# Queries turned by DMA instead of by TensorE and VectorE, in a fused attention and expert kernel

## What was changed

The parts of q lie per head in 128 columns (high, low, high, zeros) instead of 64. VectorE writes the second copy of the high part, and GpSimd clears the zeros once. Eight DMA transposes a batch, two for each pair of key heads, issued from the queue of SyncE, write `a_qs`; they replace the transposes of TensorE and the copies out of PSUM. `a_qsrc` is held once and no longer twice, so the high part of a batch waits for the transposes of the batch before, and the steps at which the parts are made move a little. `a_tr` no longer serves the queries.

```diff
-        qsrc = sb("a_qsrc", [P, 2, 2, NH, 2 * D], F16)
+        qsrc = sb("a_qsrc", [P, 2, NH, P], F16)
...
+            def turn_q(b, j):
+
+                if j == 0:
+                    sp.wait_ge(n["q_low"], b * 2 + 2)
+                    sp.wait_ge(n["q_again"], b * 2 + 2)
+                at_least(sp, n["scores"], (b - 1) * 32 + 4 * (2 * j + 2))
+                settle(sp, sp_passed)
+                for c in range(2):
+                    to = QS[:, 2 * j:2 * j + 2, :].rearrange("p v (g c s) -> p (v g) c s", g=G, c=2)[:, :, c, :]
+                    sp.dma_start_transpose(to, qsrc[:, c, 8 * j:8 * j + 8, :].rearrange("p h d -> p (h d)"))\
+                        .then_inc(q_in[j], 16)
...
                 for k in range(8):
+                    if k in (0, 1, 3, 5) and on(i - 1):
+                        turn_q(i - 1, (k + 1) // 2)
                     if now and k == 0:
                         e = expert_of(1 - par)
                         load_w2(m, e)
...
                 if q == 0:
-                    pe.wait_ge(n["q_there"], b * 4 + (kv // 2 + 1))
+                    pe.wait_ge(q_in[kv // 2], b * 32 + 32)
                     pe.wait_ge(n["k_there"], b * 2 + 2)
...
-            def turn_q(i, k, par, fused):
...
-                for hp in range(4):
-                    for c in range(2):
-                        head = 8 * j + 2 * hp
-                        last = pe.transpose(TR[:, 2 * hp + c, :],
-                                            qsrc[:, 1 - par, c, head:head + 2, :].rearrange("p a b -> p (a b)"),
-                                            ident16[:, :])
-                last.then_inc(n["q_turned"], 1)
...
-            def high_q(b, par, c):
-                at_least(act, n["q_turned"], (b - 1) * 4)
+            def high_q(b, c):
+                if c == 0:
+                    for j in range(KV // 2):
+                        at_least(act, q_in[j], b * 32)
                 act.wait_ge(n["xn_done"], b * 2 + (c + 1))
-                act.activation(qsrc[:, par, c, :, 0:D], xin[:, c, :].rearrange("p (h d) -> p h d", d=D),
+                act.activation(qsrc[:, c, :, 0:D], xin[:, c, :].rearrange("p (h d) -> p h d", d=D),
                                ACT.Copy).then_inc(n["q_high"], 1)
...
                     if on(i) and k == 6:
-                        high_q(i, par, 1)
+                        high_q(i, 0)
...
-                    if on(i) and k == 5:
-                        high_q(i, par, 0)
+                    if on(i) and k == 6:
+                        high_q(i, 1)
...
-                    if k == 5 and on(i):
-                        low_q(i, par, 0)
-                    if k == 6 and on(i):
-                        low_q(i, par, 1)
+                    if k in (6, 7) and on(i):
+                        low_q(i, k - 6)
...
-            def q_out(i, k):
...
-                    for ab in range(2):
-                        for first, size, to in ((0, 2 * D, 0), (0, D, 2 * D)):
...
-                            last = dve.tensor_copy(dst, src)
-                    last.then_inc(n["q_there"], 1)
+            def high_q_again(b, c):
+                dve.wait_ge(n["q_high"], b * 2 + (c + 1))
+                dve.tensor_copy(qsrc[:, c, :, 2 * D:3 * D], qsrc[:, c, :, 0:D]).then_inc(n["q_again"], 1)
...
+                    if k == 7 and on(i):
+                        for c in range(2):
+                            high_q_again(i, c)
```

More of the change, by code:

```diff
@@ L464, in fuse @@
                      "ctx_max", "ctx_all", "ctx_chain", "k_high", "k_low", "escaled", "v_made",
-                     "q_turned", "q_there", "k_turned", "k_there", "max_scores", "maxed",
+                     "q_again", "k_turned", "k_there", "max_scores", "maxed",
                      "max_turned", "max_high", "max_low", "scores", "exps", "p_low", "pv", "vscaled",
@@ L481, in fuse @@
         w2_in = [sem(f"e_w2_in{m}") for m in range(IT)]
+        q_in = [sem(f"a_q_in{j}") for j in range(KV // 2)]
         x_turned = [sem("e_x_turned0"), sem("e_x_turned1")]
@@ L680, in _ @@
         def _(pe):
-            pe.wait_ge(filled, 3)
-            pe.wait_ge(rows_cleared, 3)
+            pe.wait_ge(filled, 4)
+            pe.wait_ge(rows_cleared, 2)
             def values(i, k, par):
@@ L761, in turn_x @@
                     pe.wait_ge(n["x_low"], b * 2 + 2)
[L762 to L767, removed]
+                if k == 0:
+                    pe.wait_ge(n["k_there"], i * 2 if on(i) else 2 * B)
+                at_least(pe, n["x2_there"], b * 4 + k)
                 for t in range(HT):
@@ L779, in turn_k @@
                     pe.wait_ge(n["k_there"], i * 2 + 1)
-                elif on(i - 1):
-                    pe.wait_ge(n["q_there"], (i - 1) * 4 + 4)
+                else:
+                    at_least(pe, n["k_there"], i * 2)
+                    at_least(pe, n["x2_there"], (i - 3) * 4)
                 for kv in range(KV):
@@ L902, in iteration @@
                     score(i, k, par, 0, fused)
-                    turn_q(i, k, par, fused)
                     experts(i, 8 * k, par, fused)
@@ L933, in _ @@
         def _(act):
-            act.wait_ge(filled, 3)
+            act.wait_ge(filled, 4)
             def exps(i, k, par, q, fused):
@@ L1097, in _ @@
             pool.memset(ones[:, :], 1.0).then_inc(filled, 1)
+            pool.memset(qsrc[:, :, :, 3 * D:P].rearrange("p c h d -> p (c h) d"), 0.0).then_inc(filled, 1)
             pool.memset(ksrc[:, :, :, 3 * D:3 * D + 2], 1.0).then_inc(filled, 1)
@@ L1155, in low_x, with low_q @@
                                    ALU.subtract).then_inc(n["x_low"], 1)
-            def low_q(b, par, c):
+            def low_q(b, c):
                 pool.wait_ge(n["q_high"], b * 2 + (c + 1))
-                pool.tensor_tensor(qsrc[:, par, c, :, D:2 * D], xin[:, c, :].rearrange("p (h d) -> p h d", d=D),
-                                   qsrc[:, par, c, :, 0:D], ALU.subtract).then_inc(n["q_low"], 1)
+                pool.tensor_tensor(qsrc[:, c, :, D:2 * D], xin[:, c, :].rearrange("p (h d) -> p h d", d=D),
+                                   qsrc[:, c, :, 0:D], ALU.subtract).then_inc(n["q_low"], 1)
             def copy_values(b, par):
@@ L1233, in _ @@
         def _(dve):
-            dve.memset(QS[96:P, :, :].rearrange("p b c -> p (b c)").bitcast(F32), 0.0).then_inc(rows_cleared, 1)
             dve.memset(KS[96:P, :, :, :].rearrange("p a b c -> p (a b c)").bitcast(F32), 0.0).then_inc(rows_cleared, 1)
-            dve.wait_ge(rows_cleared, 2)
+            dve.wait_ge(rows_cleared, 1)
             dve.memset(KS[96:98, :, :, :].rearrange("p a b c -> p (a b c)"), 1.0).then_inc(rows_cleared, 1)
@@ L1523, in iteration @@
                 for k in range(8):
-                    q_out(i, k)
                     if k == 1 and on(i - 3):
```

## The computation

```python
def _L0_xattn_ref(q, k, v):                 # q: layernorm(x); k, v: ctx_512
    qh = q.reshape(B, S, KV, G, D).transpose(0, 2, 3, 1, 4)
    kh = k.reshape(B, S, KV, D).transpose(0, 2, 1, 3)
    vh = v.reshape(B, S, KV, D).transpose(0, 2, 1, 3)
    scores = jnp.einsum('bkgsd,bktd->bkgst', qh, kh) / scale
    weights = jax.nn.softmax(scores, axis=-1)
    out = jnp.einsum('bkgst,bktd->bkgsd', weights, vh)
    return out.transpose(0, 3, 1, 2, 4).reshape(B, S, E)
...
x = x + _L0_xattn_ref(_layernorm(x), ctx_512, ctx_512)
x = x + _moe(_layernorm(x), router_w, w1, w2)    # top 2 of 8, silu(gate) * up, weighted sum
```

## Baseline

| What | Value |
|---|---|
| Median of 3 runs | 9257.11 us |
| The profiled execution's own time | 9260.69 us |
| Its span in the profile | 9258.9 us |
| TensorE (PE) busy | 8353.0 us, 90% |
| VectorE (DVE) busy | 5898.9 us, 64% |
| ScalarE (ACT) busy | 4554.3 us, 49% |
| GpSimd (POOL) busy | 3753.9 us, 41% |
| Mean granted TensorE clock | 0.943 |

### One profiled run, no edit

One profiled execution on the slowest core, in us unless ns is written; L12 is line 12 of the kernel. 1 busy time (PEld: TensorE's weight loads), 2 busy tenths in 40 slices (PEclk: granted clock), 3 DMA queues, 4 the chain that ended last, 5 costly groups with the idle time before them and its releaser, 6 DMA issues. The chain is left out here.

```text
span 9258.9 us, 210647 instructions
## 1 busy us (share of the span) xinstructions
PE 8353.0 (90%) x72068; PEld 4835.5 (52%) x72068; DVE 5898.9 (64%) x11625; ACT 4554.3 (49%) x7066; POOL 3753.9 (41%) x4974
## 2 busy tenths in 40 slices
PE   4466679999999999999999999999999999899999
PEld 3333345555555555555555555555555555477777
DVE  7889986666766666667666666666676665122222
ACT  3477665555555555555555555555555554111111
POOL 0056654444444444444444444444444444111111
PEclk7666679999999999999999999999999999899999
DMA  9953136655556666555556665556666656566665
GB/s 363 349 195 105 60 102 170 162 161 157 156 157 162 168 167 164 160 159 154 157 162 168 161 164 155 154 157 161 168 168 163 164 157 170 154 236 238 245 239 188
DMA packets 935124, 1620.14 MB, mean 175 GB/s; under 512 B 552456, under 2 KB 572936, under 8 KB 933904
## 3 DMA queue, kind: packets, MB, share of 16 engines
q1 hardware_dynamic: 840880, 1318.82, 46.1%
q0 software_dynamic: 93152, 287.65, 13.2%
HBM read 1103.63 MB, written 407.16 MB: 163 GB/s over the span
## 5 line engine op out<-in xcount | busy, mean ns | idle before, releaser
L859 PE MATMUL e_y<-e_xt,e_w 128*128 128x512 f16 x14520 | 3559.8, 383 | 28.3 <-DMA e_xt<-e_xg 14.9
L1176 POOL TENSOR_TENSOR a_pl<-a_p,a_ph 128x512 f16<-128x512 f32 x1024 | 1287.5, 1258 | 2628.8 <-ACT a_ph L950 2627.9
L949 ACT ACTIVATE a_p<-a_sc,a_escale 128x512 f32<-128x512 f32 x1882 | 1296.5, 689 | 1965.3 <-PE a_sc L716 1899.8
L1342 DVE TENSOR_REDUCE a_nmax<-a_mx 128x2 f32<-128x512 f32 x2048 | 1403.3, 687 | 1267.5 <-PE a_mx L733 1256.3
L859 PEld LDWEIGHTS e_y<-e_xt,e_w 128*128 128x128 f16 x14520 | 1381.4, 98 | 1432.2 <-issue 93.0
L885 PE MATMUL e_y<-e_w,e_yt 128*128 128x512 f16 x7480 | 1818.7, 379 | 29.2 <-DVE e_yt L1500 24.2
L950 ACT ACTIVATE a_ph<-a_sc,a_escale 128x512 f16<-128x512 f32 x1882 | 1287.8, 684 | 0.0
L885 PEld LDWEIGHTS e_y<-e_w,e_yt 128*128 128x128 f16 x7480 | 706.0, 97 | 787.9 <-DVE e_yt L1500 49.2
L733 PE MATMUL a_mx<-a_ks,a_qs 96*128 96x256 f16 x4096 | 848.2, 291 | 271.4 <-DVE a_nmax L1342 270.2
L716 PE MATMUL a_sc<-a_qs,a_ks 128*128 128x512 f16 x1882 | 745.0, 396 | 152.2 <-ACT a_ph L950 128.8
L1363 DVE TENSOR_TENSOR a_pl<-a_p,a_ph 128x512 f16<-128x512 f32 x1024 | 746.9, 729 | 127.9 <-ACT a_ph L950 127.9
(11 more groups left out here) (208 smaller groups left out, 10713.7 us busy)
## 6 DMA issues: line engine op xcount, KB each, us to landing
e_w<-w_parts SPq DMA_DIRECT2D x935, 512.0 KB, 3.5
h_w<-w_parts SPq DMA_DIRECT2D x425, 512.0 KB, 6.5
w_parts<-w_parts SPq DMA_DIRECT2D x136, 512.0 KB, 4.7
a_x<-in_x SPq DMA_DIRECT2D x64, 1024.0 KB, 6.2
a_xres<-in_x SPq DMA_DIRECT2D x64, 1024.0 KB, 6.5
out<-a_xres SPq DMA_DIRECT2D x64, 1024.0 KB, 8.0
xn_parts<-a_xhl SPq DMA_DIRECT2D x64, 1024.0 KB, 8.3
xn_parts<-e_xg SPq DMA_DIRECT2D x56, 1024.0 KB, 13.3
```

Source lines behind the costliest of these rows:

```text
L859: last = pe.matmul(Y[:, bank, :], w1r[:, t % RING, h, pw, :], xT[:, px, h, :], start=r == 0, stop=r == 3 * HT - 1)
L949: act.activation(PF[:, q, :], src, ACT.Exp, scale=escale[:, sp_:sp_ + 1])
L1176: pool.tensor_tensor(PL[:, kv % 2, q // 2, q % 2, :], PF[:, q, :], PH[:, kv % 2, q // 2, q % 2, :], ALU.subtract).then_inc(n["p_low"], 1)
L1342: dve.reduce_max(nmax[:, half, kv * G + 2 * gp:kv * G + 2 * gp + 2], MX[:, q % 2, :, :], AX.X, negate=True).then_inc(n["maxed"], 1)
```

## Expected

The prediction took TensorE to bound the mixed stretch and VectorE to be nearest to a bound in attention alone. It summed 94 + 55 - 15 to about 135 us saved: 9122 us, between 9030 and 9215, with chance 0.88 of faster.

## Measured

The edit hardly moved the run time (-0.23%).

The changed kernel takes 9238.73 us (median of 20 runs, 9225.77 to 9256.77) against 9260.06 us (9249.55 to 9270.31, 20 runs) of the kernel before on the same chip: ratio 0.9977, 95% interval 0.997 to 0.9984. It is faster by some 21 us, clear of noise but far from the 135 us that were forecast. The profiled execution has a span of 9243.4 us.

What follows compares the result with a forecast made beforehand.

Steps and rivals of the forecast that it cites:

- TensorE bounds the mixed stretch: From 1500 to 7800 us, attention with experts: TensorE busy 5876.56 of 6100 us at clock 0.99, VectorE 68%, ScalarE 55%.
- 94 us for the removal in the mixed stretch: Attention with experts: TensorE loses 32 transposes a batch, 1.8 us each batch, over 52 batches, all on the path.
- 15 us for new waits: Whole kernel: allowance subtracted from the gains for waits that the eight DMA transposes a batch might add.
- when each pair of transposes is issued and wanted: First pair issued near an iteration's end, wanted some 16 us later; later pairs have more; transposes land in 5.9 us.
- The strongest way to the other side: Transposes share queue and engines with weight loads and experts' transposes; TensorE waits 3 us more per batch than saved, 9410 us; slower 0.08.
- a share of the DMA engines of 0.75: DMA engines: share expected to rise from 0.60 to about 0.75 with the new transposes, which they can carry.
- 55 us in the attention-only stretch: Attention alone, VectorE nearest to a bound: 12 batches save VectorE about 115 us, of which half was estimated to get through.

## Looking back

### Why the prediction was wrong

**Main cause of the measured outcome.** Turning q by DMA won some 150 to 200 us in the mixed stretch, where attention and experts run together, and a change of steps that came with it took that back. With a single buffer for the parts of q, their making was moved later by a step. The load of the next x waits for the low part of q, and the 1 MB store of `out` stands behind that load in SyncE's queue. So 2 MB started together with GpSimd's scatter-add of expert rows, which then took 12.1 us and not 7.4; ScalarE waited for the buffer that the add reads, and TensorE waited for ScalarE, 272.2 us from 1700 to 7700 us against 77.7 before. With only the load of x moved behind the last transpose of the iteration, the changed kernel took 9029.94 us, 0.9762 of the kernel before (the change as made: 0.9977). With only the steps of the q parts moved in the kernel before, without any DMA transpose of q, it took 9406.9 us, 1.017, and the mixed stretch was 163 us longer. The changed kernel has the same steps, and its mixed stretch is 153 us shorter than that: the transposes by DMA won 153 us, the moved steps cost 163, and the stretch came out 9.8 us longer.

**The prediction said that TensorE bounds the mixed stretch: right.** It was busy for 5876.56 of 6100 us there, and a wait on it was time. That is why 5 to 6 us of waiting for ScalarE, once per iteration, weighed as much as all that the removed transposes brought.

**It counted 94 us for the removal in the mixed stretch: too small.** With the steps alike it was 153 us. With the load moved as well the stretch is 6467.7 us against 6673.1 before, 205 us less, of which some belongs to the late load: the wait for ScalarE is then 50.0 us, less than the 77.7 us before the change. The prediction counted only TensorE's own 1.8 us per batch. Left out was TensorE's wait for the maxima that VectorE takes: 90.8 us before, 65.3 with only the steps moved, none in the changed kernel, 24.8 with the load moved. That the copies of q held VectorE back there is read from the order in time and was not tried alone: ahead of a wait of 3.70 us, ended at 2950.10 us, VectorE did four copies of q in 2.79 us, then one set of maxima, and then a chain of small expert instructions, two of which took 2.48 and 2.83 us, before the maxima that were waited for. The chain is there without the copies too. With the 94 us, the smaller waits for the maxima (66 us), for ScalarE (28 us) and for the second expert products' input (17 us), less 52 us of new wait for the expert rows' transposes, these rows explain some 153 of the 205 us; the rest is not assigned.

**It allowed 15 us for new waits: the step that failed.** The prediction looked at when each pair of transposes is issued and wanted, and there it was right: they land in 3.3 us, and TensorE has no wait for them from 1700 to 7700 us. It did not ask who else waits for the parts of q. The diff shows the low parts moving from steps 5 and 6 to 6 and 7; the load of x has a wait on the last of them, and in an ordered queue that wait holds the store too. The new waits cost 163 us in place of 15. After the change the trace has SyncE's queue waiting 169.0 us for the low part of q between 1700 and 7700 us, 175.6 us with only the steps moved, and none with the load moved. The Trainium skill, in "DMA: Bandwidth & Descriptors", section "Anatomy of one DMA — SWDGE (gpsimd) path", says that DMA engines wait for no semaphore and that the wait is on the issuing sequencer before dispatch. The trace agrees: the store was issued 0.76 us after the load it stood behind (4018.82, 4019.58), and with the load moved it went out before the low part of q had begun (3930.10, 3930.33). The same page of the Trainium skill, under "Issuing engines are not separate DMA queues", says that DMAs of the sync and gpsimd engines run on the same 16 DMA engines and interleave; the 12.1 us of GpSimd's add beside SyncE's 2 MB agree with it.

**The strongest way to the other side was 3 us more of waiting per batch than is saved, from sharing queue and engines: near in size, wrong in cause.** With the 1.8 us saved that is 4.8 us of new waits per batch; the loss was near 215 us over 52 batches of the mixed stretch, 4.1 us each. Its 9410 us did not come, as the removal brought more than 1.8 us. And the loss was not from the new transposes: with all of them kept and the DMA share at 0.72 it went away when one load moved.

**It expected a share of the DMA engines of 0.75: near,** 0.71, though the prediction gives no sum for it. It was not the share that counted but what started in the same microsecond.

**It counted 55 us in the attention-only stretch: 25 us as made.** The stretch ended at 1305.2 and not 1330.5 us. From 460 to 1280 us TensorE's wait for VectorE's maxima fell as hoped, from 167.7 to 100.1 us, but its wait for ScalarE rose from 36.8 to 93.5 us, and that for the two rows of maxima, which come by DMA, from 12.8 to 74.3 us. In each of the first six iterations SyncE's queue writes 9 or 10 MB of zeros, and a pair of q transposes that waits for scores now held these writes back until just ahead of the rows; with the zeros issued one step earlier the stretch ended another 25.3 us sooner. But moving the q parts alone, in the kernel before, shortened it by 23.8 us too. So how much of it is due to VectorE's relief stays open. Open is also whether the load or the store does more harm to the add; they were not tried apart.

### What to carry to other kernels

When a change moves the making of a buffer, list every wait on its semaphore, the DMA queues' first, and whatever stands behind those waits in the same queue: a transfer is delayed by the wait of its neighbour. Where a small gain is measured for a large piece of removed work, read the waits of the bounding engine by releaser before and after, and follow the grown one back to a time at which two transfers began together. Moving one issue in the queue is a cheap test of it.

### What the runs showed of the hardware

In the changed kernel a wait of TensorE cost more than its length. The stall from 4027.5 to 4033.5 us is followed by a stretch at half the clock, 1.2 of 2.4 GHz (the DMA share of so short a window can come out above 1):

```profile
core 0: us, PE busy (x) PEld busy (x) DVE busy (x) ACT busy (x) POOL busy (x), PEclk, DMA share, GB/s
4020.00:4027.50 7.50, 7.50 (x82) 4.11 (x79) 2.71 (x5) 1.83 (x3) 1.95 (x3) 1.00 0.93 282
4027.50:4033.50 6.00, 0.05 (x1) 0.02 (x1) 0.10 (x1) 1.97 (x4) 0.00 (x0) 0.82 1.11 193
4033.50:4036.00 2.50, 2.48 (x6) 0.82 (x7) 1.95 (x10) 1.72 (x3) 0.00 (x0) 0.50 0.84 155
4036.00:4038.00 2.00, 2.00 (x7) 0.91 (x6) 0.82 (x3) 0.00 (x0) 1.16 (x2) 0.50 0.48 158
4038.00:4040.00 2.00, 2.00 (x10) 0.88 (x9) 1.86 (x7) 0.68 (x2) 1.70 (x2) 0.96 0.95 338
```

TensorE did nothing for 6 us, then worked at 0.50 for 4.5 us, which by estimate loses about 2.2 us more. It is the same at the other long waits: from 1700 to 7700 us the clock records of the trace have 47 stretches at 0.50, one for each of 47 waits for ScalarE of more than 3 us, 351.6 us in all; with the load moved there are 78.5 us. Over the mixed stretch this is the fall of the mean from 0.99 to 0.97, and it came back to 0.99 when the stall was gone.

The second surprise is how little a collision needs. With 2 MB issued 3.3 to 4.1 us ahead of one scatter-add, at a mean DMA share of 0.60 in the stretch, the add took 7.4 us; with the 2 MB issued within 1.0 us of it, it took 12.1 us at a share of 0.71, and 10.6 us at 0.59, without the new transposes. With only the store ahead, by 3.6 us, it took 6.2 us at 0.72.
